# VectorE's and ScalarE's attention programs written out, with constant waits in place of register waits

**Trace summary.** One profiled execution on the slowest core, in us unless ns is written; L12 is line 12 of the kernel. 1 busy time (PEld: TensorE's weight loads), 2 busy tenths in 40 slices (PEclk: granted clock), 3 DMA queues, 4 the chain that ended last, 5 costly groups with the idle time before them and its releaser, 6 DMA issues.

```text
span 3058.6 us, 91714 instructions
## 1 busy us (share of the span) xinstructions
PE 3002.1 (98%) x36256; PEld 2325.2 (76%) x36256; DVE 1811.0 (59%) x3587; ACT 1555.8 (51%) x2949; POOL 605.4 (20%) x1462
## 2 busy tenths in 40 slices
PE   8999999899999999999999999999999999999999
PEld 7777778666666666666667888888888888888887
DVE  5777779477777777777776444441333333544445
ACT  6666655377777777777776222221433334322221
POOL 0000001355454454554542000000000000200000
PEclk9999999999999999999999999999999999999999
DMA  5333335666666666666667434412333333743311
GB/s 166 112 97 119 102 110 155 185 210 205 211 208 209 207 210 209 211 205 212 204 210 229 129 110 123 124 72 100 97 104 104 104 107 97 241 149 110 110 41 56
DMA packets 506613, 456.02 MB, mean 149 GB/s; under 512 B 33985, under 2 KB 470593, under 8 KB 501698
## 3 DMA queue, kind: packets, MB, share of 16 engines
q1 hardware_dynamic: 470402, 354.41, 38.7%
q0 software_dynamic: 35904, 96.85, 9.5%
HBM read 321.03 MB, written 130.02 MB: 147 GB/s over the span
## 4 chain that ended last, share of the span: by engine, by line
PE 76%; issue 2%; DVE 1%; DMA 1%; ACT 0%; DVEq 0%; SPq 0%
PE ps_o L1012 17%; PE ps_scores L996 15%; PE s_ps L58 8%; PE s_ps L60 8%; PE s_ps L59 8%; PE s_ps_proj L58 5%; PE s_ps_proj L59 5%; PE s_ps_proj L60 5%; PE s_ps_o L1536 1%; PE s_ps_scores L1512 1%; PE yv_ps L58 1%; PE yv_ps L60 1%; PE yv_ps L59 1%; DVE masked L944 1%; PE s_ps L1711 0%
## 5 line engine op out<-in xcount | busy, mean ns | idle before, releaser
L996 PE MATMUL ps_scores<-k_slot,q_slot 128*32 128x288 f32 (+1 forms) x8192 | 528.4, 397 | 36.2 <-DVE shift L944 30.1
L1012 PEld LDWEIGHTS ps_o<-weights_t,v_all 32*128 32x128 f32 x17408 | 499.5, 187 | 57.9 <-issue 31.8
L944 DVE CUSTOM_DVE_ANT_0 masked<-ps_scores,reach,scale_now 128x544 f32<-128x544 f32 x512 | 390.8, 763 | 256.8 <-PE ps_scores L996 251.3
L1012 PE MATMUL ps_o<-weights_t,v_all 32*128 32x128 f32 x17408 | 525.1, 273 | 4.4 <-issue 2.7
L996 PEld LDWEIGHTS ps_scores<-k_slot,q_slot 128*32 128x32 f32 x8192 | 232.4, 110 | 287.0 <-DVE shift L944 123.8
L898 ACT ACTIVATE probs<-masked,shift 128x544 f32<-128x544 f32 x512 | 381.5, 745 | 130.4 <-DVE shift L944 119.2
L957 DVE STREAM_TRANSPOSE weights_t<-probs 128x544 f32<-128x544 f32 x512 | 376.9, 742 | 11.0 <-ACT probs L903 2.0
L903 ACT ACTIVATE probs<-probs,inv 128x544 f32<-128x544 f32 x512 | 376.3, 735 | 0.0
L1095 ACT ACTIVATE s_h_hi<-s_h_raw 128x2048 fp32r<-128x2048 f32 x64 | 122.7, 1918 | 486.4 <-PE s_ps L60 481.2
L84 POOL COPY k_slot<-k_pool 128x256 f32 x1024 | 354.8, 406 | 21.0 <-issue 20.5
L58 PE MATMUL s_ps_proj<-y_hi,s_w_hi 128*128 128x512 f32 x640 | 253.3, 396 | 0.0
(11 more groups left out here) (202 smaller groups left out, 4668.4 us busy)
## 6 DMA issues: line engine op xcount, KB each, us to landing
v_all<-vpool_in SPq DMA_DIRECT2D x1024, 128.0 KB, 2.8
qT_scratch<-k_pool SPq DMA_DIRECT2D x32, 1024.0 KB, 5.1
q_slot<-qT_scratch POOLq DMA_DIRECT2D x64, 512.0 KB, 3.6
oT_scratch<-o_t POOLq DMA_DIRECT2D x128, 256.0 KB, 5.0
s_h_raw<-oT_scratch SPq DMA_DIRECT2D x32, 1024.0 KB, 5.8
aT_scratch<-s_o_t SPq DMA_DIRECT2D x32, 1024.0 KB, 5.7
s_h_raw<-aT_scratch SPq DMA_DIRECT2D x32, 1024.0 KB, 5.9
w_raw<-w_in SPq DMA_DIRECT2D x11, 1024.0 KB, 7.8
```

What stands on the lines that cost most here:

```text
L944: dve.tensor_tensor_reduce(masked[:, k % 2, :], ps_scores[:, k % 2, LOW:LOW + KEYS], reach[:, k // HK, :], scale_now[:, k // HK, k % HK:k ...
L996: m = pe.matmul(ps_scores[q * S:(q + 1) * S, k % 2, cols], q_slots[j][:, head, r * S:(r + 1) * S], k_slots[j][:, pages, head * PSIZE:(head ...
L1012: m = pe.matmul(ps_o[:, q, 0:GS], v_all[rows, j, t, e * D:(e + 1) * D], weights_t[rows, g, :, t * S:(t + 1) * S], start=t == 0, stop=t == NPP)
```

**Starting point.**

| | before |
|---|---|
| median of 3 runs | 3058.29 us (3058.16 to 3058.66) |
| the profiled execution | 3060.11 us |
| its span, first to last instruction | 3058.6 us |
| TensorE busy | 3002.1 us, 98% |
| VectorE busy | 1811.0 us, 59% |
| ScalarE busy | 1555.8 us, 51% |
| GpSimd busy | 605.4 us, 20% |

**Computes.**

```
q, k, v = projections of x; q and k normalised and rotated
k_all, v_all = cached pages of the sequence (16 pages of 32 keys), then its own 32 keys
scores = q @ k_all.T * SCALE, masked where the cached key lies beyond the sequence's length
probs  = softmax(scores)
o      = probs @ v_all
```

**Modification.** Both loops are taken away: the passes are written out one after the other, so that head numbers are plain numbers, the waits compare with constants, and the register instructions and the branch are gone. In `lowest` the counter `dve_passed` is dropped, and the wait for `reach_done` is asked for only at the first head of a sequence (k = 0 and k = 8), ahead of the wait for the scores. GpSimd's, SyncE's and TensorE's programs stay as they are.

```diff
         reach_done = hold(nc.semaphore("reach_done"))
-        dve_passed = hold(nc.semaphore("dve_passed"))
...
             def exps(n, k):
                 act.wait_ge(shift_done, n + 1)
-                if not isinstance(n, int) or n >= BUF:
+                if n >= BUF:
                     act.wait_ge(turned_w, n - BUF + 1)
...
-            pair_of(0, True, False)
-            with act.Fori(1, LAST) as i:
-                pair_of(i, False, False)
-            pair_of(LAST, False, True)
+            for i in range(LAST + 1):
+                pair_of(i, i == 0, i == LAST)
...
             def lowest(n, k, b):
+                if k % HK == 0:
+                    dve.wait_ge(reach_done, b * 2 + 3)
                 dve.wait_ge(scores_done, n + 1)
-                dve.wait_ge(reach_done, b * 2 + 3)
-                dve.sem_inc(dve_passed)
                 dve.tensor_tensor_reduce(masked[:, k % 2, :], ps_scores[:, k % 2, LOW:LOW + KEYS], reach[:, k // HK, :],
...
-                if k % G == 0 and not (isinstance(grp, int) and grp < 4):
+                if k % G == 0 and grp >= 4:
                     dve.wait_ge(pv_done, grp - 3)
...
-            pair_of(0, True, False)
-            with dve.Fori(1, LAST) as i:
-                pair_of(i, False, False)
-            pair_of(LAST, False, True)
+            for i in range(LAST + 1):
+                pair_of(i, i == 0, i == LAST)
```

More of the change, by code:

```diff
@@ L906, in copy_o @@
                 act.wait_ge(pv_done, grp + 1)
-                if not isinstance(stores, int) or stores > 0:
+                if stores > 0:
                     act.wait_ge(o_store_free[slot], stores * 16)
```

**Outcome.** Change in run time: -0.61%.

The changed kernel takes 3040.42 us (median, 3036.96 to 3042.08) against 3058.47 us for the one before on the same chip: a ratio of 0.9939, with a 95% interval of 0.9922 to 0.9956. The forecast was 3040.1 us. The profiled execution of the changed kernel took 3041.85 us, with a span of 3040.3 us and a granted clock of 0.998 of 2.4 GHz; the kernel before had 3060.11, 3058.6 and 0.999, so the clock explains nothing.

The account below looks back on a forecast made before the run. TensorE and VectorE hand work to and fro, TensorE waiting for head 1's `shift` in each group. 60 x 0.19 + 60 x 0.10 = 17.4 us, with first and last pairs 18.2, gives 3040.1 us; range 3034 to 3051.

Parts of the forecast that it names:

- Kind A: Groups of four heads whose first custom instruction on VectorE afterwards carries the scores wait itself: gain 0.19 us each, worst 0.05.
- The first rival: VectorE's custom instruction keeps its start-up behind its wait; only 8.6 us gained, 3049.7 us; chance 0.09.
- The second head: Rival: head 2's custom instruction stays late, so head 4 holds TensorE and Kind A gains nothing; 3051.5 us; chance 0.05.
- The tie worked out at 1003.87: Head 4's release by head 2's custom instruction and its own turn on TensorE coincide; free if head 2 gains equally.
- Kind B: Groups whose first head on VectorE keeps an EVENT_SEMAPHORE but loses the register instruction: gain 0.10 us each, bounds 0.07 and 0.26.
- ScalarE at nothing: ScalarE's shorter waits gain nothing, as the weights TensorE needs are some 8 us ahead.
- Registers and branches off the path at nothing: Removing VectorE's branches and register instructions gains nothing where its idle time ahead of the waits, 1.53 and 2.22 us, covers them.
- Instruction loads at nothing: At least 22 more instruction packets for VectorE and ScalarE cost nothing, since VectorE has idle time in every group.
- the slower rival: Instruction loads reach VectorE late; 24 us lost if all 22 packets were 1.09 us late on the path, 3064 us; chance 0.04.
- 0.05 or more: Wait in us still left for head 1's `shift` in each Kind A group after the change.
- The forecast of 9 us of printed waits for `shift`: TensorE's printed waits for VectorE's `shift` in the attention stretch should drop from 26.1 to some 9 us.

Follow-up runs that it names:

- the repetition: The changed kernel unaltered, run again beside the other experiments on one chip: 3040.77 us, ratio 0.9944 to the kernel before.

**Why the prediction was right, point by point.**

**What bounds the kernel.** Right: the first head's wait for scores, on VectorE, decides the group's period. The period followed that wait to some 10 ns (20 in one group of four of the kernel before) in the kernel before, the changed one and all experiments on the waits, save one group of four in the run with the loops and one wait.

**Kind A, 0.19 us.** Right: 0.181 in start and in period, 60 x 0.181 = 10.9 us where 11.4 were forecast. The 0.07 us of the earlier trace rows, taken from another instruction, held for the custom one. The first rival, its start-up staying behind the wait, is refuted by the start at 1043.90.

**The second head.** The tie worked out at 1003.87 cost nothing: the period fell by the whole 0.18. The rival's mechanism exists, though: with the loops kept and one wait, one group in four has its late second head and its period of 8266 ns.

**Kind B, 0.10 us.** The mechanism was right and this term was too small: 0.146 to 0.153 in start, 0.153 to 0.166 in period, so 60 x 0.16 = 9.6 us instead of 6.0. I had taken 0.07 from the last pair, where the register instruction is gone and the EVENT_SEMAPHORE has two waits, and 0.03 for the second of these waits. Both are there: 0.068 to 0.075 in start with the old waits written out, and together 0.103 with the loops kept and the scores asked for last. The third part, 134 ns instead of 170 to 184, comes with the counter gone or the fulfilled wait carried, and I had no row for it.

By periods the 30 passes gain 20.4 us: 4.4 as in the written-out kernel with old waits, 3.9 more with the new order of waits and the counter kept, 12.1 more without the counter, when kind A's EVENT_SEMAPHORE goes altogether. The forecast for that part was 17.4, and 20.6 were measured from head 16 to head 496 (22.6 in the repetition). The total came out at 18.05 all the same; in the profiled run 2.6 us were lost in the last groups and the values, and 1.9 stand at the start of the stage. No term of the forecast has these, and the repetition's profile lacks the loss at the end. That the median fell within 0.4 us of the forecast is therefore partly luck; other chips' runs of one kernel spread by several us (3053 to 3067 for the one before).

**ScalarE at nothing**: right, by the run with its loop kept. **Registers and branches off the path at nothing**: right, by the old waits written out, where kind A's period did not fall at all (8199 to 8205 ns).

**Instruction loads at nothing**: right on VectorE. The forecast was at least 22 packets and 32 came. VectorE waits 124 times for scores and never visibly for "issue", so the slower rival has neither its mechanism nor its price. The Trainium skill ("Runtime: NRT & Kernel Launch", Instruction fetch mechanics) calls the fetching of straight code mostly hidden; VectorE's rows agree with that. Whether TensorE's 1.58 us of "issue" are such a fetch, no row shows. The rule on taken branches in the same section, from which the prediction had saved fetches follow, holds only for a target outside the two pages at hand. A pass of VectorE's loop is some 67 listed rows ((3104 - 1161) / 29), about 4 KB at 62 bytes each, an estimate from the listing and the earlier trace rows, and that is less than one packet of 8.2 KB. So the rule probably doesn't apply here, and the run with both loops written out and the old waits shows no gain in kind A.

**What is left.** The forecast's "0.05 or more" in kind A was a lower bound far too low: at least 0.207, by the run with half the keys. The step behind it is the bar. I compared the first pair's distance to the second with the 1.98 us from the second pair to the values, as if a pair took that long at full rate. With half the keys, by the starts of the matmuls (medians), kind A's first pair takes 1.857 us, 0.18 less than in the changed kernel, and its second pair to the values 1.947, only 0.024 less. So the bar is 0.09 us longer than a pair even there, and only 0.024 us of it went with the work on VectorE; the rest is not shown to be a wait, and may be the turn to the values' shape. The forecast of 9 us of printed waits for `shift` missed the other way: 0.5 were printed. There I took the gains off the printed 26.1 us, but the printed time was gone before the wait was.

**What to carry to other kernels.**

Where an engine's late wait is on the path, look whether the working instruction carries it or an instruction of its own ahead of it. Put the wait that ends last on the working instruction and let those that are long fulfilled go ahead. How to ask for that depends on the program: written out, the wait asked for first stayed on the instruction; inside the loop the wait asked for first went to the register instruction, farthest away. So look in the trace which instruction waits. Unrolling was worth here what it changed in such waits, not the branches that it took away. And measure a hand-over by the distances between starts, or by shortening the work, since the idle time printed for TensorE's matmuls was nearly nought here while it lost a fifth of a microsecond in each group.

**What the runs showed of the hardware.**

The time from a semaphore's raise to the start of VectorE's custom instruction takes these levels in the runs (medians over the first heads):

| who holds the wait for the scores | ns |
|---|---|
| the custom instruction itself | 24 |
| an EVENT_SEMAPHORE, the custom instruction carries a fulfilled wait | 134 |
| an EVENT_SEMAPHORE with two waits and a counter, the fulfilled one asked for first | 170 |
| an EVENT_SEMAPHORE with one wait and a counter | 176 to 184 |
| an EVENT_SEMAPHORE with two waits and a counter, the fulfilled one asked for last | 205 to 212 |
| a register instruction, with an EVENT_SEMAPHORE with one wait and a counter behind it | 280 to 287 |

The register instruction thus adds 103 ns to the level without it. Where the EVENT_SEMAPHORE's row doesn't contain the wait, it is listed with only 21 or 50 ns, so most of its price stands in no row of it. The Trainium skill ("Perfetto Trace Analysis", Per-engine timelines) has VectorE's instructions decoded and moved to a queue before they wait, while an instruction of the sequencer alone waits before it is carried out and only then lets the next one be decoded. The order of the levels agrees with it: an instruction behind an EVENT_SEMAPHORE has that step still ahead of it when the semaphore comes.

Unexpected too was that a wait already fulfilled, in an EVENT_SEMAPHORE at each of 512 heads, cost nothing (8017 ns, as with none).
